# Activation steps written as bytes into float16 1024 + v, with the 1024s taken off in the biases

## The diff under test

- An activation step is written as uint8 into the lower byte of a float16 that holds 1024, which makes the float16 1024 + v. GpSimd fills `act_q` and `hid_q` with the pair of 1024s ahead of that (`fill`). The conversion to uint8 rounds and bounds; the int16 steps and the clips on VectorE are gone, and so are the three extra copies of blocks 5 to 7 on ScalarE.
- The sums of the rounded weights are accumulated in `cast_w` (for w1 in four activations instead of one). In the first bias `w1_sum` is added, after a factor of -1024, in the second `off2`, -1024 times the sum.
- The maximum is spread by a product of its column, broadcast, with the identity; the identity scaled by the maximum is gone. For the hidden values, most of the reduction over tiles stands before the take of the last tile.
- FFN1 has 22 groups and eight plain tiles instead of 23 and four.
- In FFN2 ScalarE writes all tiles of `hid_q` but the first, one semaphore count each, and from block 2 on TensorE makes the 16 products of one token tile j, then those of the next. VectorE finishes a token tile with three operations (add the bias in steps, multiply by the scale, add to x) where it finished a block; the loops are written out.

```diff
+OFFSET = 1024.0
+OFFSET_PAIR = 2.0 ** 73 * (1.0 + 25600.0 / 2 ** 23)
-        steps = sb("steps", [P, 2, 4, TB], I16)
+        steps = sb("steps", [P, 2, 4, TB], F16)
-        act_i = pool_r[:, :].bitcast(I16)
+        act_low = pool_r[:, :].bitcast(U8).rearrange("p (e two) -> p e two", two=2)[:, :, 0]
-        GROUPS = FG * len(PAIRS) - 1
+        last_tiles_at = [(n, ft) for f in (2, 1) for ft in (FG - f, FT - f) for n in (NB - 2, NB - 1)]
+        GROUPS = FG * len(PAIRS) - 2
...
+            def fill(words, i, filled):
+
+                pool.memset(words[:, i * 1024:(i + 1) * 1024], OFFSET_PAIR).then_inc(filled, 1)
+
             for n in range(1, NB):
...
+                if n == 1:
+                    fill(pool_r, 0, act_filled)
+
+            pool.wait_ge(w_turned[1], 16 * (NB // 2 - 1))
+            fill(pool_r, 1, act_filled)
+            pool.wait_ge(bias_done, 1)
+            for i in range(2, 6):
+                fill(pool_r, i, act_filled)
+            pool.wait_ge(w_turned[0], 16 * NB // 2)
+            pool.wait_ge(w_h_ready, NB)
+            for i in range(6, 8):
+                fill(pool_r, i, act_filled)
...
             sum_x(2)
+            for i in (3, 5, 6, 7):
+                pool.wait_ge(p_done[i], GROUPS)
+            for i in range(4):
+                fill(hid_words[0], i, hid_filled)
+            pool.wait_ge(p_done[4], GROUPS)
+            pool.wait_ge(h_done, 2 * FT + 8)
+            for i in range(4):
+                fill(hid_words[1], i, hid_filled)
...
-            def spread_top(count):
-
-                pe.wait_ge(top_ready, count)
-                pe.matmul(XT[0][:, 0:P], ones_col[:, 0:1].to_broadcast([P, P]), diag, start=True, stop=True
+            def spread_top():
+
+                pe.matmul(XT[0][:, 0:P], col[:, 0:1].to_broadcast([P, P]), ident[:, :], start=True, stop=True
                           ).then_inc(top_spread, 1)
...
+            plain_tile(*last_tiles[3])
+            pe.wait_ge(c21_taken, last)
+            plain_tile(*last_tiles[4])
+            pe.wait_ge(c12_taken, last)
+            plain_tile(*last_tiles[5])
+            for i in (6, 7):
+                pe.wait_ge(h_taken, BANKS + 2 * FT + i - 5)
+                plain_tile(*last_tiles[i])
...
+            for n in range(2, NB - 1):
+                for j in range(TJ):
+                    pe.wait_ge(y_taken, TJ * (n - 2) + j + 1)
+                    for ft in range(FT):
+                        if j == 0:
+                            pe.wait_ge(hid_ready, tiles_to(n) + ft + 1)
+                        mm = product2(n, j, ft, bank[TJ * (n % 2) + j], slice(0, D))
+                    mm.then_inc(y_done, 1)
...
-                act.activation(w_hs[c], w_steps, ACT.Copy).then_inc(w_h_ready, 1)
+
+                if c >= KD:
+                    act.activation(w_hs[c], w_steps, ACT.Copy, accum_out=w2_sum[:, c - KD:c - KD + 1]
+                                   ).then_inc(w_h_ready, 1)
+                    return
+                for j in range(4):
+                    ins = act.activation(w_hs[c][:, j * D:(j + 1) * D], w_steps[:, j * D:(j + 1) * D], ACT.Copy,
+                                         accum_out=w1_sum[:, 4 * c + j:4 * c + j + 1])
+                ins.then_inc(w_h_ready, 1)
...
+            for n in range(NB):
+                if n < 2:
+                    act.wait_ge(hid_filled, 4 * (n + 1))
+                else:
+                    act.wait_ge(y_done, TJ * (n - 1))
+                if n >= SLOTS:
+                    act.wait_ge(reloaded[n % 2], 16 * FQ * ((n - SLOTS) // 2 + 1))
+                for ft in range(1 if n == 0 else 0, FT):
+                    act.activation(hid_low[n % 2][:, ft, :],
+                                   hidden[:, n % SLOTS * HB + ft * TB:n % SLOTS * HB + (ft + 1) * TB],
+                                   ACT.Copy, scale=s_quant[:, ft:ft + 1]).then_inc(hid_ready, 1)
...
-                step(dve.tensor_scalar(steps[:, 1, k, cols], raw[:, at], bias1[:, k, 0:1],
-                                       s_in_inv[:, 0:1], ALU.add, ALU.mult))
-                dve.tensor_scalar(act_q[:, at], steps[:, 1, k, cols], 0.0, 255.0,
-                                  ALU.max, ALU.min).then_inc(first_act_ready, 1)
+                dve.tensor_scalar(act_low[:, at], raw[:, at], bias1[:, k, 0:1], s_in_inv[:, 0:1],
+                                  ALU.add, ALU.mult).then_inc(first_act_ready, 1)
...
+                if i == 7:
+
+                    dve.wait_ge(h_taken, BANKS + 2 * FT + 7)
+                    dve.wait_ge(c12_taken, GROUPS)
+                    dve.wait_ge(c21_taken, GROUPS)
+                    step(dve.tensor_tensor(htop[:, :], hmax[:, :], s1[:, :], ALU.mult))
+                    step(dve.tensor_reduce(col[:, :], htop[:, :], AX.X, ALU.max))
...
+            dve.wait_ge(h_taken, BANKS + 2 * FT + 8)
+            dve.tensor_scalar(col[:, :], hmax[:, FT - 1:FT], s1[:, FT - 1:FT], col[:, 0:1], ALU.mult, ALU.max
+                              ).then_inc(top_ready, 1)
...
+            dve.wait_ge(hid_filled, 4)
+            for cols in (slice(0, HALF), slice(HALF, TB)):
+                dve.tensor_scalar(hid_low[0][:, 0, cols], hidden[:, cols], s1[:, 0:1], s_h_inv[:, 0:1],
+                                  ALU.mult, ALU.mult).then_inc(first_hid_ready, 1)
...
+            def finish(n, i, j, y_bank, cols):
+
+                y = y_bank[:, cols]
+                at = n % SLOTS * WC + j * D
+                xs = x_res[:, at + cols.start:at + cols.stop]
+                dve.wait_ge(y_done, TJ * n + i + 1)
+                step(dve.tensor_tensor(y, y, b2_b[:, cols], ALU.add))
+                step(dve.tensor_tensor(y, y, s2_b[:, cols], ALU.mult))
+                dve.tensor_tensor(xs, xs, y, ALU.add).then_inc(y_taken, 1)
```

More of the change, by code:

```diff
@@ L98, in adaln_quantized_ffn @@
         sw1 = sb("sw1", [P, FT])
-        ends = sb("ends", [P, 2, KD])
-        sw2, b2_units = ends[:, 0, :], ends[:, 1, :]
+        ends = sb("ends", [P, 3, KD])
+        sw2, b2_units, off2 = ends[:, 0, :], ends[:, 1, :], ends[:, 2, :]
+        w1_sum = sb("w1_sum", [P, FT])
+        w2_sum = sb("w2_sum", [P, KD])
         sw2_inv = sb("sw2_inv", [P, KD])
@@ L218, in adaln_quantized_ffn @@
         s_h_ready = sem("s_h_ready")
+        act_filled = sem("act_filled")
+        hid_filled = sem("hid_filled")
+        consts_ready = sem("consts_ready")
         act_q_ready = sem("act_q_ready")
@@ L245, in adaln_quantized_ffn, with tiles_to @@
         y_taken = sem("y_taken")
-        sums_ready = sem("sums_ready")
         stored = [sem("stored0"), sem("stored1")]
+        g = GROUPS
+        last_banks = [R1[g % 3], R2[g % 2], R5[g % 3], R2[(g - 1) % 2], R1[(g - 2) % 3], R5[(g - 2) % 3], R1[g % 3],
+                      R2[g % 2]]
+        last_tiles = [(n, ft, to) for (n, ft), to in zip(last_tiles_at, last_banks)]
         last_pieces = [(j, bank[TJ + j], slice(0, D)) for j in range(TJ - 1)]
         last_pieces += [(TJ - 1, bank[BANKS - 1], slice(0, D // 2)), (TJ - 1, bank[0], slice(D // 2, D))]
+        def tiles_to(n):
+            return n * FT - 1 if n else -1
         block = ctx.enter_context(nc.Block())
@@ L326, in _ @@
                     spill_quarter(n, q)
+                    if n == 0 and q == 1:
+                        sp.wait_ge(ends_ready, 1)
+                        sp.dma_start(end_rows.rearrange("(h c p) -> p h c", p=P, h=3), ends[:, :, :],
+                                     allow_slow_non_contiguous=True).then_inc(ends_out, 16)
+                    if n == 1 and q == 0:
+                        sp.wait_ge(ends_out, 16)
+                        sp.dma_start(ends_b[:, :], end_rows[0:2 * D].partition_broadcast(P)).then_inc(ends_landed, 16)
+                        sp.dma_start(off2_b, end_rows[2 * D:3 * D].partition_broadcast(P)).then_inc(ends_landed, 16)
             for par in range(2):
@@ L353, in _, with reload @@
                 sp.wait_ge(spilled[par], 16 + 16 * FQ * SLOTS // 2)
-            def reload(n, it, par):
-                sp.wait_ge(reloaded[par], 16 + 16 * FQ * it)
+            def reload(n):
                 for q in range(FQ):
[L358 to L380, removed]
@@ L381, in _, with store @@
-            for n in range(SLOTS - 1):
-                store(n + SLOTS, n, n, n % 2)
-            n = SLOTS - 1
+                    sp.wait_ge(hid_ready, tiles_to(n) + 4 * (q + 1))
+                    sp.dma_start(hidden[:, n * HB + q * 4 * TB:n * HB + (q + 1) * 4 * TB],
+                                 spill[n, :, q * 4 * TB:(q + 1) * 4 * TB]).then_inc(reloaded[n % 2], 16)
+            def store(n):
+                slot = n % SLOTS
+                sp.wait_ge(y_taken, TJ * (n + 1))
+                sp.dma_start(out_blocks[(n + SLOTS) % NB],
+                             x_res[:, slot * WC:(slot + 1) * WC].rearrange("p (j d) -> p j d", d=D)
+                             ).then_inc(stored[n % 2], 16)
@@ new lines, in _ @@
+            sp.wait_ge(first_hid_ready, 2)
```

(177 more changed lines are left out.)

103 lines of the change are left out of this document (31 added, 72 removed).

## The program it belongs to

```python
fused = concat([x, mean(x, over tokens), cond, cond])        # (4, 1024, 1536)
r = relu(fused @ W.T + b)                                    # 512 wide

def quant_act_uint8(v):                                      # one scale for the whole tensor
    s = max(max(v), 1e-8) / 255
    return clip(round(v / s), 0, 255) * s, s
def quant_weight_int8_perchannel(w):                         # one scale for each row
    s = max(max(abs(w), axis=1), 1e-8) / 127
    return clip(round(w / s), -128, 127) * s, s
def quant_linear(v, w, b):
    vq, s_in = quant_act_uint8(v)
    wq, s_w = quant_weight_int8_perchannel(w)
    return vq @ wq.T + round(b / (s_in * s_w)) * (s_in * s_w)

h = relu(quant_linear(r, w1, b1))                            # FFN1, 2048 wide
out = x + quant_linear(h, w2, b2)                            # FFN2
```

## Baseline

| | |
|---|---|
| time, median of 3 runs | 327.71 us (327.63 to 328.44) |
| the profiled execution | 327.67 us, span 325.9 us |
| PE (TensorE matmul) busy | 315.4 us, 97% of the span |
| DVE (VectorE) | 266.5 us, 82% |
| ACT (ScalarE) | 210.3 us, 65% |
| POOL (GpSimd) | 81.0 us, 25% |
| granted TensorE clock | 0.999 of full speed |

### One profiled run, no edit

How to read it: one execution, slowest core, us unless ns; L and a number is a source line. 1 busy time by engine, 2 the same in 40 slices (tenths; PEclk the granted TensorE clock), 3 DMA queues, 4 the chain that set the end, 5 groups by cost and what they waited for, 6 DMA issues and landing times. The chain is left out here.

```text
span 325.9 us, 4620 instructions
## 1 busy us (share of the span) xinstructions
PE 315.4 (97%) x1489; PEld 179.1 (55%) x1489; DVE 266.5 (82%) x587; ACT 210.3 (65%) x335; POOL 81.0 (25%) x64
## 2 busy tenths in 40 slices
PE   7999999999998999899999999799999999999995
PEld 6878888888685444344444444244444444444444
DVE  1698987797797899999999998884859668595996
ACT  2446586658477999556666664189785957859700
POOL 1065642564200579991460000000000000000000
PEclk9999999999999999999999999999999999999999
DMA  6999999999947686938750240499934799777207
GB/s 228 216 249 247 232 169 241 280 264 298 320 99 82 148 353 257 372 146 348 317 241 0 100 161 0 130 340 407 413 132 169 259 421 425 275 254 257 105 27 257
DMA packets 50966, 75.27 MB, mean 231 GB/s; under 512 B 19816, under 2 KB 34432, under 8 KB 46208
## 3 DMA queue, kind: packets, MB, share of 16 engines
q1 hardware_dynamic: 50752, 74.72, 74.5%
q10 hardware_dynamic: 192, 0.28, 0.3%
HBM read 45.63 MB, written 25.17 MB: 217 GB/s over the span
## 5 line engine op out<-in xcount | busy, mean ns | idle before, releaser
L832 ACT ACTIVATE steps<-hidden,s_quant 128x512 int16 (+1 forms) x124 | 76.8, 708 | 21.2 <-DVE w_t L1127 11.2
L704 PE MATMUL bank<-w_t 128*128 128x512 f16 x256 | 56.2, 379 | 0.9 <-DVE w_t L1162 0.9
L1031 DVE TENSOR_SCALAR_CACHE_REDUCE hidden<-bank,qb,hmax 128x512 f32<-128x512 f32 x59 | 45.5, 807 | 5.1 <-PE bank L594 4.4
L469 PE MATMUL bank<-x_hi,cw_hi 128*128 128x512 f32 x128 | 48.4, 393 | 0.2 <-ACT x_hi L734 0.2
L469 PE MATMUL bank<-x_lo,cw_hi 128*128 128x512 f32 x128 | 48.4, 389 | 0.0
L469 PE MATMUL bank<-x_hi,cw_lo 128*128 128x512 f32 x128 | 48.4, 389 | 0.0
L1050 DVE CUSTOM_DVE_ANT_0 hidden<-hidden,bank,hmax 128x512 f32<-128x512 f32 x69 | 47.9, 744 | 0.0
L405 POOL TENSOR_TENSOR x_lo<-hidden,x_hi 128x512 fp32r<-128x512 f32 x28 | 35.4, 1300 | 45.9 <-ACT x_hi L734 45.9
L704 PEld LDWEIGHTS bank<-w_t 128*128 128x128 f16 x256 | 24.8, 98 | 31.7 <-DVE w_t L1162 1.5
L704 PE MATMUL bank<-w_t,pool_q 128*128 128x512 f16 x192 | 41.9, 379 | 0.0
L594 PE MATMUL bank<-pool_r,pool_q 128*128 128x512 f16 x152 | 38.2, 379 | 0.0
(11 more groups left out here) (133 smaller groups left out, 409.7 us busy)
## 6 DMA issues: line engine op xcount, KB each, us to landing
hidden_spill<-hidden SPq DMA_DIRECT2D x16, 1024.0 KB, 4.3
hidden<-hidden_spill SPq DMA_DIRECT2D x16, 1024.0 KB, 7.1
x_in<-in_x_dram SPq DMA_DIRECT2D x32, 256.0 KB, 6.4
pool_r<-in_x_dram SPq DMA_DIRECT2D x8, 1024.0 KB, 5.3
pool_q<-in_L_ffn_w_dram SPq DMA_DIRECT2D x7, 1024.0 KB, 9.9
out_dram<-pool_r SPq DMA_DIRECT2D x7, 1024.0 KB, 6.0
pool_r<-in_L_cond_W_dram SPq DMA_DIRECT2D x2, 1024.0 KB, 9.9
x_in<-in_L_ffn_w_dram SPq DMA_DIRECT2D x1, 1024.0 KB, 5.5
```

The lines of the kernel that those rows point to most:

```text
L469: return pe.matmul(REL[ot][:, :], w[:, k, ot * P:(ot + 1) * P], v[:, n % 2, k, :], start=(k == 0 and w is cw_hi and v is x_hi), stop=(k == ...
L704: mm = pe.matmul(bank[TJ * par + j][:, :], hid_q[par][:, ft, j * P:(j + 1) * P], w2_t[:, ft, :], start=(ft == 0), stop=(ft == FT - 1))
L832: ins = act.activation(steps[:, q % 2, f, :], hidden[:, bass.ds(slot * HB + ft * TB, TB)], ACT.Copy, scale=s_quant[:, ft:ft + 1])
L1031: dve.tensor_scalar(hidden[:, at:at + TB], y_bank[:, :], qb1[:, ft:ft + 1], hmax[:, ft:ft + 1], ALU.add, ALU.max, accum_out=hmax[:, ft:ft ...
```

## Expected

TensorE, busy for 97% of the span, was taken to bound the kernel. Terms of -0.6 - 1.7 - 1.4 + 0.4 + 0.45 = -2.8 us gave 324.9, put at 325.1 us for small waits; range 323.6 to 327.3.

## Measured

New time over old: 0.997, so close to no change.

| | before | changed |
|---|---|---|
| median of 17 runs | 327.53 us | 326.40 us |
| ratio to before | | 0.997, 95% interval 0.9956 to 0.9984 |
| span of the profiled execution | 325.9 us | 325.0 us |
| PE / DVE / ACT / POOL busy | 315.4 / 266.5 / 210.3 / 81.0 us | 315.9 / 256.5 / 205.3 / 95.2 us |

A forecast was written before the change was run, and what follows sets the result against it.

The forecast's parts named there:

- small waits: Waits that the fills or longer ScalarE work beside the first products add: forecast put at 325.1 us instead of 324.9.
- the step between the two layers: Behind the maximum of the hidden values: earlier reduction, no scaled identity, one operation, tiles from ScalarE; some 1.7 us saved.
- the third operation on the last piece: At the end of FFN2: one more operation of 0.44 us on the last piece, summed as +0.45 us.
- the wait of 1.2 us for VectorE: FFN1, start of the seven-product scheme: VectorE loses four clips, the wait goes; 1.4 us saved with a small wait behind.
- two more products: In FFN1: a group of 14 products becomes four plain tiles of 16, costing 0.4 us.
- The strongest rival of the forecast: First three blocks: ScalarE at 0.75 us per write stalls TensorE by 4 us, ending near 329 us; slower 0.09.
- the step that took the fills for cheap: GpSimd's fills: an estimated 0.95 us for 1024 columns; four of them fit into the six last tiles.
- The step at the first maximum: Behind the maximum of the inputs: scaling of the identity and separate clip of 0.23 us go; together 0.6 us saved.

## Afterwards

### Why the prediction was wrong

**The direction and the gains were right.** The terms of the forecast were summed to -2.8 us (-2.6 with 0.2 us for small waits); -1.1 us was measured (327.53 to 326.40 us), -0.9 us in the profiled spans. Three gains had been summed. At the step between the two layers, FFN1 and FFN2 (most of the maximum made before the last take, no scaled identity, no clip, tiles from ScalarE), 1.7 us were forecast, less 0.45 behind for the third operation on the last piece. From the end of the last plain tile to VectorE's last piece the path went from 116.43 to 114.72 us, 1.71 less. In FFN1 the wait of 1.2 us for VectorE, which still had clips to do, and a small one (1.4 forecast) against two more products (0.4) made a forecast of -1.0; from the ninth to the last tile it measured 95.40 to 94.53, -0.87. From the start of the last piece on VectorE to the end of the span, 0.17 us were added instead of 0.45: VectorE's part grew by 0.46, the store behind it was 0.29 us shorter.

**The strongest rival of the forecast did not come.** It said that ScalarE might fall behind in FFN2 because it writes every second byte, 0.75 us for each activation. At 211 to 230 us of the changed kernel ScalarE is packed and TensorE loses nothing (per column: stretch, length, busy time and count of PE, PEld, DVE, ACT, POOL, clock, DMA share, GB/s):

```profile
211.00:230.00 19.00, 19.00 (x90) 8.65 (x89) 9.94 (x16) 19.00 (x32) 0.00 (x0) 1.00 0.90 366
```

32 activations in 19 us are 0.59 us each. Over all of FFN2 they take 0.62 us each (78.6 us for 127), as in the kernel before (76.8 us for 124):

```profile
L875 ACT ACTIVATE w_t<-hidden,s_quant 128x512 uint8<-128x512 f32 x64 | 39.6, 710 | 7.8 <-PE bank L734 7.8
L875 ACT ACTIVATE pool_q<-hidden,s_quant 128x512 uint8<-128x512 f32 x63 | 39.0, 711 | 7.1 <-PE bank L734 7.0
```

**What failed is the step that took the fills for cheap.** The forecast called the fills cheap: it priced one of 1024 columns at 0.95 us of GpSimd (it takes 0.91), asked whether GpSimd has the time, and put 0.2 us for small waits on top. GpSimd has the time, but its work cost TensorE 1.63 us through VectorE. The main cause of the missing gain is that GpSimd's fills and weight sums (its sums of weight quarters for the scheme of seven products) now run under VectorE's operations between the stages and block them, and that TensorE waits for the result. Two places:

- The new operation that puts the factor -1024 on `w1_sum`, the accumulated sums of the rounded weights, took 2.22 us amid five fills. It delayed the last take of a relation and the product that spreads the first maximum: 2.28 us behind stage one's last product instead of 1.71. With that operation moved ahead of the fills it took 0.17 us and the gap was 1.43. (The kernel then took 326.58 us, 0.9954 of the kernel before, an interval that overlaps the changed kernel's, so this part rests on the profile.)
- The bias of FFN1 is made by small operations behind the first scale and the roundings of block 0. With the last two of the eight fills and the weight sums beside them, three of the small ones took 1.00, 1.05 and 1.02 us instead of 0.17 to 0.23, the roundings 0.71 us more, and the ninth tile of FFN1 came 0.78 us later. With only these two fills and the weight sums held back until the bias is ready the stretch to that tile went from 7.70 back to 6.92 us.

With six fills and the weight sums held back, both collisions are gone by intent: the two stretches shrink by 0.86 and 0.78 us, and the kernel took 325.57 us beside 327.93 us for the kernel before on the same chip, 0.9936 (0.9914 to 0.9957). With only the last two fills and the sums held back it took 325.29 us, 0.9925 (0.9906 to 0.9944), clear of the changed kernel's 0.997 (0.9956 to 0.9984); but there the factor happened to get through in 0.47 us, so this time too has both collisions out of TensorE's way, one of them by luck.

Both places together are 1.63 us (0.85 and 0.78) of the 1.9 us between the -2.8 of the sum and the -0.9 of the profiles. The rest is mainly 0.42 us by which stage one ended later and 0.13 us in FFN1, less 0.28 us at the end of the span. The step at the first maximum had been forecast at -0.6; from stage one's last product to FFN1's first it measured +0.31 (3.65 to 3.96), and with the collisions out of the way -0.54 (3.11): the mechanism was right, and what lay across it was not in the sum. The sum had no term either for the factor, a new operation on the way to the first maximum; by itself it costs TensorE next to nothing, as the -0.54 beside the -0.6 shows. The reverse test agrees: the eight fills alone, put into the kernel before, made it slower, 328.63 us, 1.002 (1.0008 to 1.0031).

The removal of the clips (the bounding to 0 to 255 on VectorE) has a part here too: before, GpSimd's weight sums waited for the first clip, and that came after the bias operations. Now they wait for ScalarE's rounding instead, so this accidental order is gone; the sums began at 108.36 instead of 109.13 us, with the bias not yet ready. The forecast did not look at what had started GpSimd.

The Trainium skill's page "SBUF — State Buffer", section "SBUF: two separate sides", says that VectorE in a two-port mode and GpSimd hold a shared pair of ports by turns, each for a whole instruction. The slow operations that end as GpSimd's do agree with it: 2.22 us ending at 99.83 beside fills that end at 99.81. No view here shows the mode of a VectorE operation. The same page of the Trainium skill, section "Who interferes with whom", says that an operation with two SBUF inputs collides only with a GpSimd instruction that reads. The two-input operations here agree: 0.16 us beside a fill, 1.02 us beside a sum. How long the wait is differed with back-to-back fills: in one kernel the factor got through behind the running fill (0.47 us), in the other it let two ends of fills pass and waited for the fifth (2.22 us). Why is not shown.

**Stage one, and what stays open.** The last product of stage one started 0.42 us later in the changed kernel (100.47 us), and at 100.61 to 100.85 in its three variants, against 100.05 before and 99.75 in the kernel before with fills. The new sums in the weight casts are not the cause: the first of them runs at 32.70 us, and from 32 to 100 us TensorE makes the same 288 products of the relations in 65.57 busy us in either kernel, with no wait recorded. What differs lies ahead: the first of these products starts at 10.44 instead of 9.67 us, after x landed 0.28 us later. Why is open, and as each profile is one execution, so is whether it belongs to the change: the variant that starts earliest (9.40) shares the changed kernel's code up to there.

### What to carry over

When work moves to GpSimd, it isn't enough that GpSimd has time and that its result isn't late: look at what VectorE does in the same microseconds, above all the few-column operations in a chain that TensorE waits for; here they grew from 0.2 to 1 or 2 us. Put such work where VectorE reads banks (its takes stayed at 0.81 us), and order it by a semaphore behind the chain. And when an operation is removed, ask which engine used its semaphore as a starting signal, since its place in the order goes too.

### What was unexpected of the hardware

- A VectorE operation of 0.17 us took 2.22 us amid five fills of 0.91 us each on GpSimd; in another kernel the same operation, 2.29 instead of 2.35 us behind the start of the fills, took 0.47 us.
- VectorE's takes of banks were untouched: 0.81 us each at 109 to 112 us in the kernel in which six fills (107.41 to 112.83) run beside them, and 0.81 in the kernel before.
- ScalarE writes uint8 to every second byte at the pace of int16 to whole words: 0.62 us each for the one (127 in 78.6 us) and for the other (124 in 76.8 us). A single one lasts 0.71 us by its row: neighbours overlap.
